# Group 0's keys picked out of the key parts, and the second sequence's keys formed during group 0

**Profile.** The page is one execution under the profiler, slowest core; times in us unless marked ns, Lnnn a source line. Parts: engine busy times, 40 slices in busy tenths (PEclk is TensorE's granted clock), DMA queues, the critical chain, the costliest instruction groups (busy, mean ns, idle before and its releaser), DMA issues. The chain is left out here.

```text
span 501.3 us, 8734 instructions; the slowest of 8 cores (496.9 to 501.3 us)
## 1 busy us (share of the span) xinstructions
PE 421.6 (84%) x3211; PEld 292.4 (58%) x3211; DVE 323.1 (64%) x729; ACT 277.2 (55%) x532; POOL 139.8 (28%) x185
## 2 busy tenths in 40 slices
PE   8998989998999988489989858956469987377986
PEld 8454544554455533368868737945347776255875
DVE  4588857888899920455466565636966535995435
ACT  2653867776778788245353324426347645449543
POOL 4659640441330000320000230005652011781000
PEclk9998989999899999569999967986789999789999
DMA  4323750424311000475000000000000000000000
GB/s 107 103 63 60 112 119 12 109 45 95 68 28 41 3 3 1 116 236 156 0 2 1 1 0 1 2 1 0 0 1 1 1 2 1 0 0 1 2 1 22
DMA packets 15324, 19.02 MB, mean 38 GB/s; under 512 B 7055, under 2 KB 12232, under 8 KB 15282
## 3 DMA queue, kind: packets, MB, share of 16 engines
q1 hardware_dynamic: 11570, 12.06, 8.9%
q0 software_dynamic: 3712, 6.41, 6.9%
HBM read 11.84 MB, written 0.79 MB: 25 GB/s over the span
## 5 line engine op out<-in xcount | busy, mean ns | idle before, releaser
L908 DVE TENSOR_REDUCE a1m_maxima<-a1m_side 128x1 f32<-128x512 f32 (+1 forms) x208 | 126.6, 665 | 24.4 <-PE a1m_side L676 23.5
L850 ACT ACTIVATE a1m_probs<-a1m_score 128x1024 f32<-128x1024 f32 (+1 forms) x104 | 106.2, 1024 | 38.1 <-PE a1m_score L739 37.3
L676 PE MATMUL a1m_side<-a_k,a_q 64*128 64x512 f32 (+1 forms) x256 | 79.3, 421 | 3.7 <-DMA a_k<-a_k_lo 2.9
L739 PE MATMUL a1m_score<-a_q,a_k 64*128 64x256 f32 (+1 forms) x416 | 75.3, 317 | 0.4 <-DMA a_q<-a1m_shift_rows 0.4
L676 PEld LDWEIGHTS a1m_side<-a_k,a_q 64*128 64x128 f32 x256 | 40.3, 189 | 48.6 <-issue 23.1
L770 PE MATMUL a1m_o<-a1m_probs,a_v 128*9 128x256 f32 (+1 forms) x832 | 65.9, 389 | 2.3 <-ACT a1m_oT L857 0.9
L739 PEld LDWEIGHTS a1m_score<-a_q,a_k 64*128 64x128 f32 (+1 forms) x416 | 47.9, 187 | 8.1 <-issue 6.9
L339 POOL DMA_DIRECT2D a_k<-a_k_hi x28 | 14.4, 520 | 67.7 <-ACT a1m_shift_rows L825 43.5
L1997 ACT ACTIVATE arena<-tr_score,tr_bias_s,tr_q_factor_s 128x128 f32<-128x128 f32 (+1 forms) x64 | 30.2, 508 | 2.8 <-DVE tr_bias_s L2073 2.7
L1821 POOL TENSOR_TENSOR tr_part_a_s<-tr_qk_rows_s,t_rot_a 128x512 f32<-128x512 f32 x16 | 24.0, 1519 | 18.5 <-ACT tr_qk_rows_s L1983 15.5
L161 POOL MEMSET ln_power<- 128x4 f32 x4 | 0.4, 104 | 98.9 <-POOLq L91 98.8
(11 more groups left out here) (321 smaller groups left out, 926.7 us busy)
## 6 DMA issues: line engine op xcount, KB each, us to landing
arena<-in_L_ffn_W_dram POOLq DMA_DIRECT2D x16, 128.0 KB, 4.9
t_wqkv<-in_L_ffn_wqkv_dram SPq DMA_DIRECT2D x2, 768.0 KB
a_k<-a_k_hi SPq DMA_DIRECT2D x28, 50.0 KB
a_k<-a_k_hi POOLq DMA_DIRECT2D x28, 50.0 KB, 2.5
a_k<-a_k_lo POOLq DMA_DIRECT2D x28, 50.0 KB, 3.4
a_k<-a_k_lo SPq DMA_DIRECT2D x28, 50.0 KB
m_w<-in_L_ffn_W_dram SPq DMA_DIRECT2D x1, 1364.0 KB, 8.5
a_ctx<-in_ctx_dram SPq DMA_DIRECT2D x2, 576.0 KB
```

What stands on the lines that cost most here:

```text
L676: mm = pe.matmul(side[bank][:, j * width:(j + 1) * width], q4[b][rows, h0 // 2 + p, qt * P:(qt + 1) * P], k4[n % SLOTS][rows, p, at:at + w ...
L739: return pe.matmul(score_ps[step % 2][0:n, cols], k4[g % SLOTS][rows, p, t * P:t * P + n], q4[b][rows, h0 // 2 + p, :], start=True, stop=True)
L850: act.activation(probs[step % NPB][0:n, :], score_ps[step % 2][0:n, :], ACT.Exp, scale=float(HD1) ** -0.5).then_inc(probs_done, 1)
L908: dve.tensor_reduce(to, from_, X, ALU.max).then_inc(max_done, 1)
```

**Timings so far.**

- median of 3 runs: 507.17 us (504.35 to 507.63)
- profiled execution: 503.12 us, span 501.3 us (slowest core)
- TensorE, VectorE, ScalarE busy: 421.6, 323.1, 277.2 us
- mean granted TensorE clock: 0.911 to 0.928
- first product of the attention stage: 12.27 us
- first instruction of ScalarE in that stage, released by the DMA of the gates: 13.59 us
- first maxima reduction starts: 16.23 us
- TensorE's wait at 39.8 us for group 1's placed keys: 0.86 us
- one K tile of 512: product (two passes), minus-identity product: 1.02 us, 0.50 us
- four context transposes of a T unit: 0.64 us
- first scores of a step: 44.16 us
- last exponentials of the stage: just before 200 us

**Task.**

```python
q = (x @ wq + bq).reshape(B, Sq, H, D).transpose(0, 2, 1, 3)      # x is layer-normed
k = (y @ wk + bk).reshape(B, -1, H, D).transpose(0, 2, 1, 3)      # y: 1601 x 96
v = (y @ wv + bv).reshape(B, -1, H, D).transpose(0, 2, 1, 3)
scores = jnp.einsum('bhqd,bhkd->bhqk', q, k) / jnp.sqrt(jnp.asarray(D, x.dtype))
attn = jax.nn.softmax(scores, axis=-1)
out = jnp.einsum('bhqk,bhkd->bhqd', attn, v)
...
return out @ wo + bo
```

**Modification.** Group 0's tiles no longer come from the weights. Each is the sum of two fp32r products of 0/1 matrices (`key_sources`) with the finished high part and the finished low part of the keys; ScalarE copies the sum once and adds the ones of the shift row as a bias. The last, short tile is computed 512 columns wide. So K tiles of the first sequence move ahead of G tiles, three of them take the low part on VectorE instead of TensorE, and Glow is gone. The second sequence's transposes and keys move from places 21 to 39 to 5 to 12, its values from 44 to 56 to 21 to 33, and the first sequence's values from 10 to 14 to 14 to 16. Eight filler products (`keep_warm`) at the end of the layer norm are gone, and the 0/1 matrices are built on VectorE before x lands.

```diff
@@ -219,10 +219,10 @@
 SHIFT_AT, LEAD, VALUES_AFTER = 0.5, 4, 0.6
 SHIFT_ROWS_IN = 16 * 2
 
-PLACES = {("H", 0): (-2.8, 2.8), ("Q", 0): (0.1,), ("G", 0): (-3.0, -1.5, 1.6, 9.2), ("G", 1): (3.6, 5.6, 7.2, 9.5),
-          ("K", 0): (1.2, 3.2, 4.6, 6.3), ("Glow", 0): (-2.0, 0.6, 2.6), ("Glow", 1): (4.4, 6.6, 8.4), ("Klow", 0): (2.3, 4.2, 5.4),
-          ("V", 0): (10.3, 11.3, 12.3, 13.6), ("T", 1): (21.4, 23.4, 25.4, 27.4), ("K", 1): (30.4, 33.4, 36.4, 39.4),
-          ("Klow", 1): (30.9, 33.9, 36.9), ("V", 1): (44.4, 48.4, 52.4, 56.4)}
+PLACES = {("K", 0): (-6.0, -4.6, 0.5, 2.5), ("Klow", 0): (None, None, 1.2, None), ("H", 0): (-5.0, 3.3), ("Q", 0): (3.6,),
+          ("G", 0): (-3.5, -1.0, 2.2, 8.3), ("G", 1): (4.3, 6.3, 7.3, 8.6),
+          ("T", 1): (5.2, 5.7, 6.6, 7.6), ("K", 1): (9.2, 10.2, 11.2, 12.2), ("Klow", 1): (9.8, 10.8, 11.8, None),
+          ("V", 0): (14.2, 14.9, 15.5, 16.2), ("V", 1): (20.8, 24.8, 28.8, 32.8)}
 
 SPARE = "TKVNWFHGQ"
@@ -230,7 +230,7 @@
 def low_on_tensor(u):
 
     what, n, c = u
-    return c < len(PLACES.get((what + "low", n), ()))
+    return PLACES[what + "low", n][c] is not None
 
 
 def attention_stream():
@@ -250,7 +250,7 @@
     for s in range(NGRP * KT):
         events.append((step_at[s] + 0.2, ("scores", s, 0)))
         events.append((step_at[s + 1] + VALUES_AFTER, ("values", s, 0)))
-    events += [(at, (what, n, c)) for (what, n), places in PLACES.items() for c, at in enumerate(places)]
+    events += [(at, (what, n, c)) for (what, n), places in PLACES.items() for c, at in enumerate(places) if at is not None]
     return [what for _, what in sorted(events, key=lambda e: e[0])]
@@ -276,16 +276,15 @@
             return part if dt is F32 else part.bitcast(dt)
 
 
-        self.wk_rows = early(DC + 1, QP * P).rearrange("p (g r) -> p g r", r=P)
+        self.key_sources = [s.sb(f"key_sources{i}", [P, QP, P], F32R) for i in range(2)]
         self.wq_rows = early(P, QP * P).rearrange("p (h r) -> p h r", r=P)
         self.q_masked = [s.sb(f"q_masked{i}", [P, S], F32R) for i in range(QP)]
-        self.k_masked = [s.sb(f"k_masked{i}", [P, BANK], F32R) for i in range(2)]
         self.q_hi, self.q_lo = early(P, NT * P, F32R), early(P, NT * P, F32R)
         self.bq_row, self.bq_rows, self.ones = early(1, D), early(1, QP * P).rearrange("p (h r) -> p h r", r=P), early(1, S)
         self.ctxT = [early(DC + 1, KT * P), s.sb("ctxT", [DC + 1, KT * P])]
         self.zero, self.bo, self.gated_bo = early(P, P), early(P, D), early(P, D)
         self.minus_ident = s.sb("minus_identity", [P, P], F32R)
-        self.low_queries, self.low_keys = s.sb("low_queries", [P, 1]), s.sb("low_keys", [P, 1])
+        self.low_queries, self.shift_ones = s.sb("low_queries", [P, 1]), s.sb("shift_ones", [P, 1])
         self.wq, self.bq = s.sb("wq", [P, D]), s.sb("bq", [P, 1])
         self.wv = s.sb("wv_and_bias", [DC + 1, D])
         self.wo = s.sb("wo", [P, D])
@@ -372,16 +371,23 @@
                 pool.wait_ge(self.e["ctxT_ones"], b + 1)
 
         def vector(dve):
-            for rows in (self.wk_rows, self.wq_rows, self.bq_rows):
-                dve.memset(rows[:], 0.0).then_inc(self.e["rows_zeroed"], 1)
+            for rows in (*(part[:].bitcast(F32) for part in self.key_sources), self.wq_rows[:], self.bq_rows[:]):
+                dve.memset(rows, 0.0).then_inc(self.e["rows_zeroed"], 1)
             dve.memset(self.ones[:], 1.0)
-            dve.memset(self.low_keys[:], 0.0).then_inc(self.e["low_set"], 1)
-            dve.wait_ge(self.e["low_set"], 1)
-            for t in (1, 3):
-                dve.memset(self.low_keys[t * QUAD:(t + 1) * QUAD, :], 1.0).then_inc(self.e["low_set"], 1)
             dve.wait_ge(self.e["made"], 1)
             low = k.ident[:].rearrange("p (a r) -> p a r", r=2 * HD1)[:, :, HD1:2 * HD1]
             dve.tensor_reduce(self.low_queries[:], low, XY, ALU.add).then_inc(self.e["low_set"], 1)
+            shift_at = k.ident[:].rearrange("p (i r) -> p i r", r=HALF)[:, :, SHIFT_ROW:SHIFT_ROW + 2]
+            dve.tensor_reduce(self.shift_ones[:], shift_at, XY, ALU.add).then_inc(self.e["low_set"], 1)
+            dve.wait_ge(self.e["rows_zeroed"], 4)
+            for part, rows in enumerate(self.key_sources):
+                for p in range(QP):
+                    to = rows[:, p, :].rearrange("p (i t r) -> p i t r", i=2, r=QUAD)[:, :, part, 0:2 * HD1]
+                    for i in range(2):
+                        h = 2 * p + i
+                        src = k.ident[:, h * HD1:(h + 1) * HD1].unsqueeze(1).broadcast_to([P, 2, HD1])
+                        ins = dve.tensor_copy(to[:, i].rearrange("p (c d) -> p c d", d=HD1), src)
+            ins.then_inc(self.e["rows_done"], 1)
             dve.wait_ge(self.e["x_in"], 16)
 
         def tensor(pe):
@@ -406,7 +412,6 @@
         def tensor(pe):
             for c in range(KCH // 2, KCH):
                 self.turn_context(pe, self.early[c], 0, c).then_inc(self.e["early_full"], 1)
-            self.keep_warm(pe, self.spare, 8)
 
         def scalar(act):
             for c in range(KCH // 2, KCH):
@@ -414,18 +419,7 @@
                 self.copy_columns(act, self.early[c], 0, c)
 
         def vector(dve):
-            dve.wait_ge(self.e["rows_zeroed"], 3)
             dve.wait_ge(self.e["wq_in"], self.FIRST_WEIGHTS)
-
-            for p in range(QP):
-                to = self.wk_rows[:, p, :].rearrange("p (t r) -> p t r", r=QUAD)
-                for i in range(2):
-                    h = 2 * p + i
-                    copies = to[:, 2 * i:2 * i + 2, 0:2 * HD1].rearrange("p t (c d) -> p t c d", d=HD1)
-                    src = self.wk[:, h * HD1:(h + 1) * HD1].unsqueeze(1).unsqueeze(1).broadcast_to([DC + 1, 2, 2, HD1])
-                    dve.tensor_copy(copies, src)
-                    ins = dve.memset(to[DC:DC + 1, 2 * i, SHIFT_ROW:SHIFT_ROW + 2], 1.0)
-                ins.then_inc(self.e["rows_done"], 1)
             for p in range(QP):
                 for i in range(2):
                     h = 2 * p + i
@@ -451,6 +445,9 @@
 
     def chunk(self, c):
         return slice(c * BANK, min((c + 1) * BANK, NK))
+
+    def first_chunk(self, c):
+        return slice(c * BANK, (c + 1) * BANK) if c < KCH - 1 else slice(NK - REST_W, NK)
 
     def copy_columns(self, act, src, b, c):
         at = self.chunk(c)
@@ -498,8 +495,8 @@
         o_full, o_out, rden_done, o_normed, ocols_done, y_done = map(sem, ("o_full", "o_out", "rden_done", "o_normed", "ocols_done", "y_done"))
         max_full, max_done, shift_neg, shift_split, shift_done = map(sem, ("max_full", "max_done", "shift_neg", "shift_split", "shift_done"))
         shift_in = [sem(f"shift_in{i}") for i in range(2)]
-        low_full, first_q_masked, first_q_done, first_k_masked, first_k_done, q_hi_done, q_done, q_stored, bo_gated = map(
-            sem, ("low_full", "first_q_masked", "first_q_done", "first_k_masked", "first_k_done", "q_hi_done", "q_done", "q_stored", "bo_gated"))
+        low_full, first_q_masked, first_q_done, first_k_done, q_hi_done, q_done, q_stored, bo_gated = map(
+            sem, ("low_full", "first_q_masked", "first_q_done", "first_k_done", "q_hi_done", "q_done", "q_stored", "bo_gated"))
         block = s.block()
 
         stream = attention_stream()
@@ -530,8 +527,8 @@
             for i, u in enumerate(stream):
                 if u[0] in ("scores", "values"):
                     yield u, use, None
-                elif u[0] in ("Glow", "Klow"):
-                    yield u, use, bank_of[(u[0][0], *u[1:])]
+                elif u[0] == "Klow":
+                    yield u, use, bank_of[("K", *u[1:])]
                 elif i < first_scores and u[0] != "M":
                     bank_of[u] = len(side) + early % (len(banks) - len(side))
                     yield u, use, bank_of[u]
@@ -628,7 +625,7 @@
             last = {}
 
             def unit(u, use, bank):
-                if u[0] in ("Glow", "Klow"):
+                if u[0] == "Klow":
                     less_high(u, banks[bank])
                     return
                 if bank in last:
@@ -640,11 +637,7 @@
 
                 what, n, c = u
                 at = a.chunk(c)
-                if what == "Glow":
-                    nth = first_tiles.index((n, c))
-                    high, done = a.k_masked[nth % 2][:], (first_k_masked, nth + 1)
-                else:
-                    high, done = k_hi[n][:, at], (khi_done, KCH * n + c + 1)
+                high, done = k_hi[n][:, at], (khi_done, KCH * n + c + 1)
                 pe.wait_ge(*done)
 
                 pe.matmul(to[:, 0:at.stop - at.start], a.minus_ident[:], high, start=False, stop=True, skip_group_check=True).then_inc(low_full, 1)
@@ -684,8 +677,10 @@
                     pe.matmul(at, a.wq_rows[:, c, :], k.xnT[:, 0:S], start=True, stop=False)
                     mm = pe.matmul(at, a.bq_rows[:, c, :], a.ones[:], start=False, stop=True)
                 elif what == "G":
-                    at = a.chunk(c)
```

(32 more changed lines are left out.)

**Outcome.** The kernel now needs 1.6% more time.

The changed kernel takes 513.62 us (median of 4 runs, 512.96 to 518.42), the kernel before 506.63 us beside it. The ratio is 1.0158, with a 95% interval of 1.0102 to 1.0214: slower by about 1.6%, outside the range forecast. The profiled execution took 518.42 us and is the longest of the four, while that of the kernel before took 503.12 us, less than any of its runs here; so the traces lie further apart than the medians. Some executions of any of these kernels have the cores of one die at a lower clock and are some per cent longer; the ratios leave them out.

A forecast was written before the change was run, and what follows sets the result against it. TensorE was taken to set the pace until group 0's maxima are done; afterwards TensorE, VectorE and ScalarE cost nearly the same per step. Sum: -6 + 1 + 1.3 + 1 - 1.3 = -4 us, so 503 us, range 498.5 to 508.

The forecast's parts named there:

- about 2 us (1 in group 0, 1 for the values behind it): Ahead of the first step: group 0 grows by about 1 us of TensorE; values after 38 us, where VectorE leads, add 1 us.
- the values' 3.5 us: First stage, group 0: the values move out of it, taking 3.5 us of TensorE (24 passes, 288 ns, overlapped).
- the second sequence's 7 us of transposes and keys: Moved into group 0: four T units and four K units of the second sequence, 2.2 + 4.8 us of TensorE.
- the 1.3 us that a shorter wait and a better clock were to give there: After 38 us: the wait for placed keys (0.86 us) and some of the reduced clock (0.86) should go, -1.3 us.
- the steps would cost about 6 us less without that work: Between 50 and 80 us: 16.6 steps without the second sequence's transposes and keys cost about 6 us less.
- the first maxima would come about 1.3 us later: Start of group 0: keys wait for high and low parts, two key copies precede the first pick; +1.3 us.
- two products instead of an fp32 product and a subtraction would save TensorE time: Group 0's key tiles: two one-pass products, about 0.86 us, replace two 607 ns passes and a 546 ns subtraction product.
- the 2.5 us given: Group 0: about 2.5 us of TensorE saved over eight key tiles, two of them small before, all full after.
- The rival named in the forecast, 512 us: TensorE stalls 1 us at each of eight picks; 50 to 80 us gives back only 2 us; slower had 0.11.

**Why the prediction was wrong.**

The forecast was 503 us, 4 us faster; the kernel became slower by 1.6% (1.0102 to 1.0214), from 506.63 to 513.62 us. The main cause is TensorE's clock: in the profiled execution of the changed kernel every core runs for 20 to 25 us between 10 and 38 us at the lower of its two levels, 1.2 instead of 2.4 GHz, in a stretch in which TensorE sets the pace (busy 25.24 of 26 us). In the kernel before no core spends any time there at that level. With eight filler products put back and six more ahead of the first two picks, that stretch is at the full level up to 34 us on every core and the ratio to the kernel before falls to 1.0036 (1.0009 to 1.0064).

- **The clock in the first 38 us was not in the sum at all.** The removal of the eight fillers has no term in the forecast's sum, and every duration of the first 38 us was kept at the full clock. This is the step that failed. Two things together bring the low stretch about: the missing fillers, and the picks (the two products that form each tile of group 0 out of the finished key parts) with the first sequence's keys ahead of them. Taking only the eight fillers out of the kernel before gives low stretches of 3.4 to 6.8 us on five of eight cores and costs 0.7% (1.0069, 1.0040 to 1.0098). The picks, earlier keys and missing fillers, with the moved work at its old places, give 23.7 to 26.5 us of it on five cores, 8 to 10 us on three, and cost 1.3% (1.0132, 1.0083 to 1.0181). Putting only the fillers back in the changed kernel leaves about 20 us of low clock on two of eight cores, and 1.0088 (1.0051 to 1.0126). In that execution the two cores started their exponentials at 62.0 and 65.5 us, the six others at 54.0 to 56.7 us. The trace has what TensorE did before the clock fell, on the slowest core of the changed kernel:

```profile
11.70 1.10 PE L458 MATMUL a1m_score<-arena,a_wk_and_bias 96*128 96x512 f32 x2 [1.34 <-PEq L104]
...
15.44 0.79 PE L683 MATMUL a1m_score<-a_k_hi,a_key_sources 128*128 128x512 f32 x1
...
17.22 0.76 PE L683 MATMUL a1m_score<-a_k_hi,a_key_sources 128*128 128x512 f32 x1 [0.56 <-DVE a_k_lo L466]
```

  TensorE stood for 1.34 us where the fillers had been, and the clock is 0.85 in the window from 12 to 15 us and 0.50 from there on: on this core the fall stands before the first pick. The picks and their waits for VectorE's low parts then lie within the low stretch, which lasts until past 34 us. With the eight fillers back, the two cores that fell did so only between 17 and 19 us, behind the first picks' waits.

  The wait where the fillers had been does not decide it alone. Every core of the kernel before without its fillers has it, 1.0 to 1.5 us, and three of them kept the full clock past 24 us all the same, one of these after a wait of 1.5 us. In the changed kernel with the moved work at its old places, a core with the very same wait kept it until past 29 us:

```profile
12.03 1.10 PE L458 MATMUL a1m_score<-arena,a_wk_and_bias 96*128 96x512 f32 x2 [1.34 <-PEq L104]
```

  What in this makes the clock fall, or stay low, is not shown finer than that. The Trainium skill (TensorE: Matmul & The Clock Gate, "What's actually happening") says that the gate is throttled by default and that activity releases it, and that it knows only a half and a full level; the levels of 0.50 and 1.00 in the windows agree. The same page of the Trainium skill, in its section "A second HAM failure mode: psum-queue depth-cycling", tells of a kernel in which small idle times between groups of products made the gate swing; the fall here, with TensorE idle for up to 1.6 us between products, may be of that kind, and no run here decides it.

- **That the work moved ahead of the first step would delay it by about 2 us (1 in group 0, 1 for the values behind it): wrong, it was 9.45 us.** With the places alone changed in the kernel before, the first exponential started at 55.6 us instead of 46.15. The forecast subtracted the values' 3.5 us from one stretch and let VectorE hide most of them in the next; but both stretches stand ahead of the first step, so the second sequence's 7 us of transposes and keys are added in full. Two costs come on top. TensorE waits 0.61 to 0.78 us for ScalarE at each of three new subtraction products, as nothing stands between a tile and its subtraction (2.2 us). And the values run at the lower clock, 2.07 us for eight passes instead of 1.16; the time below the full clock after 38 us, 6.8 to 10.2 us a core before, is 13.6 to 20.5 us with the move. Of the 1.3 us that a shorter wait and a better clock were to give there, the wait for the placed keys did go (0.9 to 1.6 us on the cores of the kernel before, none with the move); the clock went the other way. Added up, these terms come to somewhat more than 9.45 us, so a part of them is hidden; which part was not read out.

- **That the steps would cost about 6 us less without that work: right in direction, 8.7 us in size** (142.3 instead of 151.0 us from the first to the last exponential with the move alone, 142.5 in the changed kernel). It was paid for in full ahead of the first step: with the move alone the ratio is 0.9994 (0.9962 to 1.0025).

- **That the first maxima would come about 1.3 us later: nearly right where the clock held, 1.5 to 1.9 us.** In the changed kernel they start at 19.2 us (median of the cores), against 16.2 us before. With the moved work at its old places, the three cores that kept the clock started them at 17.7 to 18.1 us, the others at 19.2 to 21.1 us.

- **That two products instead of an fp32 product and a subtraction would save TensorE time: right, where the clock holds.** The two products of a pick take 0.50 and 0.40 us at the full clock, here on a core of the changed kernel with the eight fillers back:

```profile
28.89 0.50 PE L684 MATMUL a1m_score<-a_k_hi,a_key_sources 128*128 128x512 f32 x1
29.23 0.40 PE L684 MATMUL a1m_score<-a_k_lo,a_key_sources 128*128 128x512 f32 x1
...
32.90 1.13 PE L459 MATMUL a1m_score<-a_ctxT,a_wk_and_bias 96*128 96x512 f32 x2
```

  There the second sequence's first key tile starts at 32.90 us; with the places alone changed in the kernel before, without picks, it starts at 34.26 us, although its first maxima came 1.8 us earlier. The sum left out part of the saving. It takes the last, short tile as 512 columns wide, as the text ahead of the forecast does; it is picked 66 columns wide. And the first sequence's keys need one subtraction product on TensorE instead of three (two tiles move to VectorE, not three), about 0.43 us of TensorE's time each. So the saving is larger than the 2.5 us given.

- **The rival named in the forecast, 512 us, came near the time by another way.** It put 1 us of waiting on each of eight picks and left the clock alone. The waits are there for the first two or three picks; the time went into products that took 1.6 to 1.8 times as long (0.79 and 0.63 us for a pick's two, 2.07 instead of 1.13 us for a key tile's).

With the clock held, what is left of the change is about zero (1.0036 and, with fillers at all waits for key parts, 1.0025 with an interval that contains 1). The move only shifts time from the steps to the stretch ahead of them. The picks' saving is largely used up by the later first maxima: on the six cores that kept the clock with the eight fillers back, the first exponential starts at 54.0 to 56.7 us, with the move alone at 54.4 to 57.5 us; with six more fillers the median is 56.2 us, and nothing is left of it. How much the second low stretch, near 40 to 60 us, costs by itself was not separated; it is there in the kernel before too, only shorter.

**What to carry to other kernels.**

In this kernel the filler products in front of a stretch that TensorE bounds were part of its price: before taking them out, or putting a TensorE-to-ScalarE-to-VectorE-to-TensorE chain right behind them, look at the granted clock in windows on every core, and count the stretch at half the clock as a case with a chance of its own. Work moved out of a bounded steady phase gains only if it lands where TensorE has idle time; ahead of the first step of a pipeline it is paid again in full. A product that needs the result of the one just before it, by way of another engine, should have other work placed between the two; here the bare waits came to 2.2 us, and placing work there was not tried.

**What the runs showed of the hardware.**

- One execution of one program had, on cores of the same chip, either no low clock before 34 us or about 20 us of it (with the eight fillers back: six cores and two). The median over cores hides it; the time of the slowest core does not.
- Once low, the clock stayed low although TensorE was busy for all of a window: 11.92 of 12 us between 24 and 36 us at 0.50 on core 7 of the changed kernel. In the kernel before without fillers, with the fp32 products of the key tiles, it came back after 3.4 to 6.8 us where it had fallen before 24 us; with picks, earlier keys and waits in their place it took 20 us or more where it had fallen before 20 us.
- The same idle time did not always bring the fall: a wait of 1.34 us ahead of the stage stands on a core whose clock fell before 15 us and on one that held it until past 29 us.
- Six small fillers (three at each of two waits, where three take 0.83 us) together with eight at the end of the layer norm were enough to hold the clock on all eight cores up to 34 us.
